# Nibbles of W1 and W3 by one-input instructions, with the halves of the model width as upper and lower nibbles

## The diff under test

The nibbles of a block of W1 or W3 were separated by a two-input flip of the sign bits (XOR with a constant tile) and two two-input masks on pairs of 16-bit values. Now four one-input instructions flip and mask in one go, straight from the raw rows: two for each nibble, over five and three of the eight groups of 64. The raw rows lie 80 elements apart instead of 64. The upper nibbles (not shifted, so 16 times as large) fill the first half of the block and the lower ones the second, so the halves of the model width that the seven products use are now the upper and the lower nibbles. The offset is therefore a constant for each half, and `scale` is two instructions. The scales are brought into the new order by three copies ahead of their transposes, and x is split into the same halves where it is combined and rounded; GpSimd's subtractions there are in more and smaller instructions. GpSimd's remainders of the weights and the unpacking of W2 are as before.

```diff
@@ -122,8 +122,12 @@
         s3_sb = kb(8.3125, 1.3125).rearrange("p (i g) -> p i g", g=2 * K)
         s31_sb = kb(9.625, 0.0625)
         nmax, rsum, rinv = (kb(9.6875 + n / 32, 1 / 32) for n in range(3))
-        even_row, upper_row, row_part = (kb(9.828125 + n / 256, 1 / 256) for n in range(3))
+        upper_row, row_part = (kb(9.828125 + n / 256, 1 / 256) for n in range(2))
         stats1 = kb(9.78125, 3 / 64).rearrange("p (h s) -> p h s", h=2)
+
+        s1_order = kb(0, 1.3125).rearrange("p (i a j) -> p i a j", a=4, j=K // 2)
+        s3_order = kb(16, 1.3125).rearrange("p (i a j) -> p i a j", a=4, j=K // 2)
+        s31_order = kb(1.3125, 0.0625).rearrange("p (a j) -> p a j", a=4)
         s2_sb = early[:, 10 * KB:10 * KB + 2 * MB * ROWG].rearrange("p (r k) -> p r k", k=ROWG)
         ident = kb(11.5, 0.5)
         ident16 = kb(12, 0.25).bitcast(fp16)
...
@@ -142,6 +146,24 @@
 
         xc = wf
         x16 = w13[:, 0:7]
+        def half_of(odd, e):
+
+            return xc[:, 2 * odd:2 * odd + 2, :].rearrange("p j l -> p (j l)").rearrange("p (c e w) -> p e c w", e=2, w=G)[:, e]
+
+        def x_block(j):
+            return xc[:, j, :].rearrange("p (c w) -> p c w", w=G)
+
+        def x_sources(part):
+            if part in "ab":
+                batch = xc[:, 2 * "ab".index(part):2 * "ab".index(part) + 2, :].rearrange("p j l -> p (j l)")
+                return batch.rearrange("p (c e w) -> p e c w", e=2, w=G)
+            j, count = X_PARTS[part]
+            return xc[:, j:j + count, :].rearrange("p j (c w) -> p j c w", w=G)
+
+        def x_rounded(part, low):
+            j, count = X_PARTS[part]
+            return x16[:, j:j + count, low, :].rearrange("p j (c w) -> p j c w", w=G)
+
         X_PARTS = {"a": (0, 2), "b": (2, 2), "c": (4, 2), "d": (6, 1)}
 
 
...
@@ -307,7 +329,7 @@
 
         def raw_rows(name):
 
-            return raw[:, place_of[name] % 2].rearrange("p m r j -> p (m r j)")[:, 0:K * G].rearrange("p (c j) -> p c j", c=K)
+            return raw[:, place_of[name] % 2].rearrange("p m r j -> p (m r j)").rearrange("p (c j) -> p c j", c=K)[:, :, 0:G]
 
 
         NORM_AT = {2: 0, 5: 1, 8: 2, 11: 3}
...
@@ -582,18 +604,20 @@
                 if first:
                     pool.wait_ge(s_x2, 2 * p + 2)
                     after(pool, s_xlo["d"], p)
-                    nc.gpsimd.tensor_tensor(xc[:, 4:6, :], xc[:, 2:4, :], xc[:, 0:3:2, :], ALU.subtract).then_inc(s_t, 1)
+                    nc.gpsimd.tensor_tensor(x_block(4), half_of(1, 0), half_of(0, 0), ALU.subtract).then_inc(s_t, 1)
+                    nc.gpsimd.tensor_tensor(x_block(5), half_of(1, 1), half_of(1, 0), ALU.subtract).then_inc(s_t, 1)
                 if last:
-                    pool.wait_ge(s_t, 3 * p + 1)
-                    nc.gpsimd.tensor_tensor(xc[:, 6, :], xc[:, 3, :], xc[:, 4, :], ALU.subtract).then_inc(s_t, 1)
-                    pool.wait_ge(s_t, 3 * p + 2)
-                    nc.gpsimd.tensor_tensor(xc[:, 2, :], xc[:, 1, :], xc[:, 6, :], ALU.subtract).then_inc(s_t, 1)
+                    pool.wait_ge(s_t, 4 * p + 2)
+                    nc.gpsimd.tensor_tensor(x_block(6), half_of(1, 1), x_block(4), ALU.subtract).then_inc(s_t, 1)
+                    pool.wait_ge(s_t, 4 * p + 3)
+                    nc.gpsimd.tensor_tensor(half_of(1, 0), half_of(0, 1), x_block(6), ALU.subtract).then_inc(s_t, 1)
 
             def x_low(p, part):
-                j, count = X_PARTS[part]
                 pool.wait_ge(s_xhi[part], p + 1)
-                nc.gpsimd.tensor_tensor(x16[:, j:j + count, 1, :], xc[:, j:j + count, :], x16[:, j:j + count, 0, :],
-                                        ALU.subtract).then_inc(s_xlo[part], 1)
+                for j in range(X_PARTS[part][1]):
+                    last = nc.gpsimd.tensor_tensor(x_rounded(part, 1)[:, j], x_sources(part)[:, j], x_rounded(part, 0)[:, j],
+                                                   ALU.subtract)
+                last.then_inc(s_xlo[part], 1)
 
             def normalise_scales():
                 pool.wait_ge(s_pow, 9)
...
@@ -721,16 +745,15 @@
                                      scale=rstd2[:, o:o + 1]).then_inc(s_x2, 1)
 
             def x_high(p, part):
-                j, count = X_PARTS[part]
                 if part == "a":
                     act.wait_ge(s_x2, 2 * p + 1)
                 else:
-                    act.wait_ge(s_t, 3 * p + 3)
+                    act.wait_ge(s_t, 4 * p + 4)
                 after(act, x_turned[part], 16 * p)
                 if p == NP:
 
                     act.wait_ge(s_end[1], 1)
-                nc.scalar.activation(x16[:, j:j + count, 0, :], xc[:, j:j + count, :], ACT.Copy).then_inc(s_xhi[part], 1)
+                nc.scalar.activation(x_rounded(part, 0), x_sources(part), ACT.Copy).then_inc(s_xhi[part], 1)
 
             def copy_proj(n):
                 act.wait_ge(s_projT, n + 1)
...
@@ -759,7 +782,7 @@
                     else:
                         n, m = name
                         src = sT_end if is_end(n) else sT[m][n % NT * 2 * K:(n % NT + 1) * 2 * K]
-                        src = src.rearrange("(c e) h -> e c h", e=2)[e]
+                        src = src.rearrange("(e c) h -> e c h", e=2)[e]
                         dst = dst.rearrange("p (c h) -> p c h", c=K)
                     src = src.unsqueeze(0).to_broadcast([G] + list(src.shape))
                     act.dma_start(dst, src).then_inc(sc_in[g % 2], 16)
...
@@ -1282,24 +1306,24 @@
                 dve.wait_ge(raw_in[g % 2], loads[g])
                 if g > 0:
                     dve.wait_ge(w_turned[(g - 1) % 2], 16 * ((g - 1) // 2 + 1))
-                rows = raw[:, g % 2].rearrange("p m r j -> p (m r j)") if duo else raw_rows(name).rearrange("p c j -> p (c j)")
-                flip, upper, lower, shift = (consts[:, n:n + 1] for n in range(4))
-                if g >= 2:
-                    dve.wait_ge(s_w, scalings[g - 2])
-                count = 10 * G if duo else K * G
+                if not duo:
+
+                    halves = raw[:, g % 2].rearrange("p m r j -> p (m r j)").bitcast(i16).rearrange("p (c j) -> p c j", c=K)
+                    for e, mask in enumerate((0xF0, 0x0F)):
+                        for c0, c1 in ((0, 5), (5, K)):
+                            last = nc.vector.tensor_scalar(nat[:, e * HALF + c0 * G:e * HALF + c1 * G], halves[:, c0:c1, 0:2 * G:2],
+                                                           0x88, mask, ALU.bitwise_xor, ALU.bitwise_and)
+                    last.then_inc(s_unp, 1)
+                    return
+                rows = raw[:, g % 2].rearrange("p m r j -> p (m r j)")
+                flip, lower, shift = (consts[:, n:n + 1] for n in range(3))
+                dve.wait_ge(s_w, scalings[g - 2])
+                count = 10 * G
                 packed = turned[:, g % 2, 0:count]
                 nc.vector.tensor_tensor(packed, rows.bitcast(i16)[:, 0:2 * count:2],
                                         flip.bitcast(i16)[:, 0:1].to_broadcast([P, count]), ALU.bitwise_xor).then_inc(s_pack, 1)
-                dve.wait_ge(s_pack, g + 1)
+                dve.wait_ge(s_pack, name + 1)
                 packed = packed.bitcast(i32)
-                if not duo:
-                    src = packed.rearrange("p (c j) -> p c j", c=K)
-                    dst = nat[:, :].bitcast(i32).rearrange("p (c e j) -> p c e j", c=K, e=2)
-                    for e, mask in enumerate((upper, lower)):
-                        last = nc.vector.tensor_tensor(dst[:, :, e, :], src, mask.unsqueeze(2).to_broadcast([P, K, G // 2]),
-                                                       ALU.bitwise_and)
-                    last.then_inc(s_unp, 1)
-                    return
                 i = 2 * (name % DUOS)
                 src = packed.rearrange("p (m r j) -> p m r j", m=2, j=G // 2)
                 dst = nat[:, :].bitcast(i32).rearrange("p (t m e j) -> p t m e j", t=2, m=2, e=4)
...
@@ -1338,9 +1362,11 @@
                 if n > 0 and m == 1:
                     dve.wait_ge(s_lo["y0"], n)
                     dve.wait_ge(s_lo["y1"], n)
-                w = wf[:, 2 * m:2 * m + 2, :].rearrange("p j l -> p (j l)")
-                nc.vector.scalar_tensor_tensor(out=w, in0=turned[:, g % 2], scalar=offset[:, 0:1], in1=sc[:, g % 2, :],
-                                               op0=ALU.add, op1=ALU.mult).then_inc(s_w, 1)
+                for e, offset in enumerate((-128.0, -8.0)):
+                    part = slice(e * HALF, (e + 1) * HALF)
+                    last = nc.vector.scalar_tensor_tensor(out=wf[:, 2 * m + e, :], in0=turned[:, g % 2, part], scalar=offset,
+                                                          in1=sc[:, g % 2, part], op0=ALU.add, op1=ALU.mult)
+                last.then_inc(s_w, 1)
 
             def combine_w(n):
 
...
@@ -1453,12 +1479,16 @@
 
             def rows_of_parts():
 
-
```

(36 more changed lines are left out.)

## The program it belongs to

```python
x = x + xattn(layernorm(x), ctx, ctx)        # q, k, v: 128x128 projections; softmax over 8 heads; out projection

def dequant_q40(w, s, out_features, in_features):      # w: rows of 64 bytes
    msb = w >> 4
    lsb = (w & 15 ^ 8) - 8
    g = jnp.concatenate([msb, lsb], axis=1).reshape(-1, 64)
    return (g * s[:, None]).reshape(out_features, in_features)
n = layernorm(x)
h = silu(n @ W1.T) * (n @ W3.T)              # W1, W3: 2752 x 1024
x = x + h @ W2.T                             # W2: 1024 x 2752
```

## Baseline

| What | Value |
|---|---|
| time, median of 3 | 1585.14 us (1581.1 to 1587.05) |
| profiled execution, its own time | 1588.3 us |
| its span | 1586.5 us |
| TensorE matmul busy | 1456.1 us (92%) |
| VectorE busy | 1204.3 us (76%) |
| ScalarE busy | 495.1 us (31%) |
| GpSimd busy | 658.7 us (42%) |
| mean granted TensorE clock | 0.979 |
| line 1291 (flip, all blocks) | 130 times, 232.2 us, mean 1787 ns |
| line 1299 (masks, W1 and W3) | 172 times, 144.8 us, mean 882 ns |
| line 612 (GpSimd's remainders) | 174 times, 340.0 us, mean 1964 ns |

### Profiler output for the unedited kernel

One profiled execution on the slowest core, in us unless ns is written; L12 is line 12 of the kernel. 1 busy time (PEld: TensorE's weight loads), 2 busy tenths in 40 slices (PEclk: granted clock), 3 DMA queues, 4 the chain that ended last, 5 costly groups with the idle time before them and its releaser, 6 DMA issues. The chain is left out here.

```text
span 1586.5 us, 19769 instructions
## 1 busy us (share of the span) xinstructions
PE 1456.1 (92%) x7105; PEld 724.5 (46%) x7105; DVE 1204.3 (76%) x1585; ACT 495.1 (31%) x874; POOL 658.7 (42%) x476
## 2 busy tenths in 40 slices
PE   8999869989989888999999799999899999999999
PEld 7888733443334333444344334444333443444443
DVE  5777678988989988577776679889889996544543
ACT  4676632333223333222222123333323332211110
POOL 2465644444444444255554344444444443222221
PEclk9999999999999999999899899999999999999999
DMA  5587864444444444269998554444444442477763
GB/s 144 165 194 192 189 155 94 102 99 106 106 107 106 106 100 105 50 155 200 164 244 173 143 147 105 104 96 106 107 107 106 107 109 57 115 135 114 174 126 95
DMA packets 361647, 202.72 MB, mean 128 GB/s; under 512 B 211826, under 2 KB 324174, under 8 KB 361550
## 3 DMA queue, kind: packets, MB, share of 16 engines
q1 hardware_dynamic: 257742, 133.02, 37.2%
q10 hardware_dynamic: 103808, 68.44, 18.2%
HBM read 135.34 MB, written 17.31 MB: 96 GB/s over the span
## 5 line engine op out<-in xcount | busy, mean ns | idle before, releaser
L1041 PE MATMUL bank<-xT,w 128*128 128x512 f16 x1208 | 462.5, 383 | 88.4 <-DVE hbuf L1421 73.9
L612 POOL TENSOR_TENSOR w<-wf,w 128x512 f16<-128x512 f32 (+2 forms) x174 | 340.0, 1964 | 452.5 <-ACT w L806 452.5
L1042 PE MATMUL bank<-xT,w 128*128 128x512 f16 x1208 | 462.3, 383 | 0.0
L1043 PE MATMUL bank<-xT,w 128*128 128x512 f16 x1208 | 461.8, 382 | 0.0
L806 ACT ACTIVATE w<-wf 128x512 f16<-128x512 f32 (+2 forms) x174 | 158.8, 936 | 546.6 <-PE bank L1043 334.3
L1160 PE MATMUL bank<-w,hbuf 128*128 128x512 f16 x672 | 257.3, 383 | 17.5 <-POOL w L617 17.5
L1291 DVE TENSOR_TENSOR turned<-raw,consts 128x512 int16<-128x512 int16 (+1 forms) x130 | 232.2, 1787 | 47.0 <-DMA turned<-nat 41.6
L1162 PE MATMUL bank<-w,hbuf 128*128 128x512 f16 x672 | 257.0, 382 | 0.0
L1161 PE MATMUL bank<-w,hbuf 128*128 128x512 f16 x672 | 256.9, 382 | 0.0
L1041 PEld LDWEIGHTS bank<-xT,w 128*128 128x128 f16 x1208 | 118.9, 98 | 254.5 <-issue 100.8
L1375 DVE SCALAR_TENSOR_TENSOR w<-turned,sc 128x512 f32<-128x512 int16 x88 | 115.7, 1314 | 141.0 <-POOL w L617 133.2
(11 more groups left out here) (124 smaller groups left out, 1485.8 us busy)
## 6 DMA issues: line engine op xcount, KB each, us to landing
sc<-s2T ACTq DMA_DIRECT2D x88, 256.0 KB, 4.5
raw<-in_L_ffn_w_dram SPq DMA_DIRECT2D x84, 256.0 KB, 3.0
sc<-s1T ACTq DMA_DIRECT2D x84, 256.0 KB, 4.4
sc<-s3T ACTq DMA_DIRECT2D x84, 256.0 KB, 3.9
hbuf<-in_x_dram SPq DMA_DIRECT2D x16, 512.0 KB, 4.8
hbuf<-in_ctx_dram SPq DMA_DIRECT2D x16, 512.0 KB, 5.7
x_res<-hbuf SPq DMA_DIRECT2D x16, 512.0 KB, 6.2
raw<-in_L_ffn_w_dram SPq DMA_DIRECT2D x40, 192.0 KB, 3.8
```

What stands on the lines that cost most here:

```text
L612: nc.gpsimd.tensor_tensor(w[:, :, 1, :], wf_part(part), w[:, :, 0, :], ALU.subtract).then_inc(s_lo[part], 1)
L1041: nc.tensor.matmul(dst, w_hi, x_hi, start=start, stop=False, skip_group_check=more)
L1042: nc.tensor.matmul(dst, w_hi, x_lo, start=False, stop=False, skip_group_check=more)
L1043: return nc.tensor.matmul(dst, w_lo, x_hi, start=False, stop=stop, skip_group_check=more)
```

## Expected

The prediction took TensorE, with one hole per tile waiting for the low part, to bound the projections. It reckoned 1,585 - 67 (some 90% of 73.9 us) + 1 = about 1,519 us, range 1,502 to 1,545 us.

## Measured

Faster: a run takes 4.8% less time than it did.

The kernel after the change takes 1511.88 us (median of 4, 1498.19 to 1514.82), beside 1586.1 us (1581.1 to 1591.34) for the kernel before, measured again: a ratio of 0.9515, interval 0.9447 to 0.9582. The profiled execution has a span of 1507.4 us.

A forecast was written before the change was run, and what follows sets the result against it.

The forecast's parts named there:

- The standstill: Second block's unpacking: two-input flip waits for GpSimd's remainder; one-input form takes about 1.35 us, low part comes 2.9 us earlier.
- a hole: Projections, once per tile: TensorE's first product waits for the hidden state's low part, 73.9 us in 38 waits.
- The other standstill: Ahead of the other block's nibbles: it passes to the two-input scaling behind, where there is slack; no size given.
- The sum: Projections: some 90% of the 73.9 us removed, 67 us, and 1 us allowed back, giving about 1,519 us.
- The 1 us back for reordering: Allowance added to the forecast time for reordering scales and splitting x: 1 us.
- The small costs: Two scalings in place of one cost about 0.1 us; raw rows land in 256-byte pieces but are fetched two blocks ahead.

## Afterwards

### Why the predicted time was right, and the bound that it named was not

**The main cause.** In the kernel before, two-input VectorE instructions that unpack the nibbles of W1 and W3 stand still while GpSimd computes a remainder of the weights beside them, and the one-input form, in groups of five and three, does not. That made VectorE's queue take 20.1 us or more for a tile for which TensorE needs 18.1 us. With a second SBUF input given back to the unpacking, and everything else as after the change, the kernel took 1586.3 us; with one input 1511.9 us; the kernel before takes 1586.1 us. From GpSimd's side: the kernel before with its longest remainder cut from 3.09 to 1.16 us (the low parts of two of its three blocks left out) took 1513.2 us, with VectorE's instructions untouched. The rest of the change (new layout, fewer unpacking instructions in a chain, 256-byte pieces, split scalings) made no measurable difference on balance while the standstills were there; its parts were not measured one by one.

**The standstill: right.** The prediction read it from a 676 ns flip that took 3.56 us beside a 3.09 us remainder. After the change four one-input instructions take 1.39 us beside such a remainder; the prediction had 1.35 us. The Trainium skill, page "SBUF — State Buffer", section "Who interferes with whom", has the rule that a VectorE instruction with two SBUF inputs and a GpSimd instruction reading SBUF exclude one another, and frees one with a single input as long as it is outside the two-port modes. The traces agree: the stretched flip ended 0.55 us after the remainder did, and a mask column read as second input was enough to bring the standstill back.

**One input alone is not the condition.** The prediction took the one-input form to run beside GpSimd without looking at the split into five and three groups. With four and four the kernel took 1537.5 us, and single one-input instructions reached 3,156 ns against 489 ns. The Trainium skill, page "VectorE: DVE Perf Modes", section "What auto-detection actually checks", lets a one-source instruction use both ports when the outermost dimensions of source and destination are both even or equal. The traces agree: with four groups in the source and 256 elements in a row in the destination, 256 elements took 277 ns, while with five and three groups 320 took about 478 and 192 took 343 ns. So the gain needs both properties, and the odd split carries 26 us of it.

**What bounds the kernel: wrong.** The prediction said that TensorE bounds the projections but for a hole, which arises because the low part of the hidden state is queued behind a standing instruction. Moving that low part ahead of it in the kernel before gave 1585.5 us against 1587.7 us without the move: nothing. The wait of 73.9 us for the low part was replaced by one of 65.2 us for ScalarE's copy of the first product. What set the pace was the whole round of VectorE's queue for a tile. Between two low parts (421.45 and 441.55 us) VectorE's only idle time was 0.73 us, in which ScalarE worked (from 433.63 us) on a sum that VectorE itself had ended at 433.59 us:

```profile
434.32 0.75 DVE L1415 SCALAR_TENSOR_TENSOR tmp<-tmp,h_scale,bank 128x512 f32<-128x512 f32 x1 [0.73 <-ACT bank L830]
...
437.27 3.56 DVE L1291 TENSOR_TENSOR turned<-raw,consts 128x512 int16<-128x512 int16 x1
440.87 0.76 DVE L1299 TENSOR_TENSOR nat<-turned,consts 128x256 int32<-128x256 int32 x2
441.55 0.68 DVE L1421 TENSOR_TENSOR hbuf<-bank,hbuf 128x512 f16<-128x512 f32 x1
```

The round was 20.1 us, against 84 matmuls of a full tile that start 0.2158 us apart in the trace, 18.1 us. In about a third of the rounds VectorE waited 1.5 to 1.9 us more for the transposing DMA, and they took 20.7 us. The hole in TensorE's work was the difference of the two paces, and showed at whatever wait came last. The prediction's subtraction gave the right size all the same, because the same 2.9 us of standstill leave the queue under either reading, and the time then stops near TensorE's pace: 18.63 us a tile were measured after, in the mean.

**The other standstill: free, but by another path than the prediction named.** The prediction said that the standstill of a step's first unpacking would pass to the scaling behind it, and that there was slack for it. It cost nothing in the change, but for the most part it did not pass there. In 25 of 42 steps VectorE waited 2.2 to 4.9 us for the transposing DMA ahead of the first unpacking, and the two scalings behind it then took 1.28 us, their shortest; in the other 17 they took up to 4.2 us. The prediction did not have what happened behind the second unpacking: there the two scalings took 2.25 us in 35 of 38 steps, so that about 1 us of that standstill came back each time. Together the 172 scalings had a mean of 1,029 ns beside a median of 684, (1,029 - 684) x 172 = 59 us, and the pace stayed near TensorE's.

Giving only the first unpacking its second input back left a tile at 18.6 us and the time at 1519.9 us, some 8 us above the change, which the intervals do not separate from it. This slack exists only because the second unpacking no longer stands. With the second input given back to the second unpacking alone the kernel took 1553.4 us, and letting the first stand as well cost another 33 us (1586.3 us). The prediction drew its slack from a queue that had next to none before.

**The sum.** The prediction took 67 us off the 73.9 us of waiting, and added 1 us: 1,519 us. The two projections became 67.4 us shorter. That the two agree to within 1 us is in part luck: 56.6 us of the gain lie between the first and the last low part of each half, where those waits were, and 10.7 us ahead of the first; and TensorE's waits after the change include 13.6 us for ScalarE's copy of the first product, which the sum does not have. The span shrank by 11.7 us more. Of this 7.4 us lie between the two projections, where W2 is at work: 256.8 us before, 249.4 us after, and 253.9 us with the second input back in both unpackings. The other 4.3 us lie ahead of the first projection, where other runs of nearly the same program differ by as much (201.0 to 207.0 us to its first product). The 1 us back for reordering did not show. The cause of the difference outside the projections stays open.

**The small costs** are there and not seen in the pace: raw rows land in a median of 4.2 us in place of 3.0 us, and VectorE idles 96.1 us for the transposing DMA ahead of the unpacking in place of 25.4 us, while TensorE's matmuls fill 96% of the span.

### What to carry to other kernels

A standstill behind GpSimd is booked as busy time and never as a wait, so look at the longest of a group of VectorE instructions beside the shortest, and check both how many inputs it reads from SBUF and, with one input, whether its access pattern gives it the quicker form that stands still as well; the form that is slower alone can give the faster kernel. When a producer is late in an in-order queue, compare the time that the whole queue needs for a tile with that of the engine that waits: if the queue is the longer one, moving the late instruction forward gains nothing, and only a shorter round does.

### What the runs showed of the hardware that I had not expected

- A one-input instruction on 16-bit data with a source step of two took 277 ns for 256 elements with four groups in its source, and stood up to 3,156 ns behind GpSimd; for 320 elements in five groups it took about 478 ns and never more than 489 ns.
- A second input of one column, read over and over, is enough for a standstill: with it the same 320-element instruction had a mean of 1,487 ns in place of 478.
- A standstill moves to the next two-input instruction rather than vanish: from the flip to a sum of weights (712 to 1,280 ns in the mean) when one line was moved, and from the second unpacking to the scalings behind it (1.28 to 2.25 us for two) in the change itself.
- With the unpacking in one-input form the transposing DMA landed in a median of 4.5 us, against 3.1 us before. With the even split, which has the same small pieces in its raw load, it was 3.1 us again, so the pieces alone are not the cause; what is stays open. In the kernel before with the shorter remainder, with the old layout and pieces, it was 3.5 us.
